# Vector products of q and k, weight splits and the tail of the projection rearranged in a graph attention kernel

## The chip, the cores and the metric

One core of one Trainium2 chip runs the whole kernel in one launch. The metric is the device time of that launch in microseconds (us), the median of three runs. The profile is that of one further execution.

## The reference

Only what the kernel's first half computes matters here. There are N = 10,000 nodes with 512 features, E = 2,500 edges (`src`, `dst`) and 8 heads:

```python
x_norm = _layernorm(x, ln_g, ln_b)
q = (x_norm @ Wq + bq); k = (x_norm @ Wk + bk); v = (x_norm @ Wv + bv)
scores = einsum('ehd,ehd->eh', q[origin], k[destination]) * SCALE
ws = scores * edge_weights
e = exp(ws - segment_max(ws, origin)[origin])
att = e / (segment_sum(e, origin)[origin] + 1e-16)
values = segment_sum(att[:, :, None] * v[destination], origin).reshape(N, D)
x1 = _layernorm(x + x + (values @ W1 + b1) @ W2 + b2)
...
# then two graph convolutions of x1 over the same edges, (h + x1) * 0.5, and a last layernorm
```

## The kernel before

The kernel projects edge ends and not nodes. It runs in stages. Between two stages stands a barrier of all engines (`end_part`), so a stage begins when the slowest engine has ended the one before. Products in 32 bits are made of three: each operand is split into a high part (a copy rounded to the matrix format, mostly by ScalarE) and a low part (what is left, mostly by VectorE), and `product` (L184 to L191) runs 12 matmuls of 128x512 for one tile.

**Preparation** (to 49 us) loads and splits the weights of q, k and v, counts which nodes are used (`place_i`, semaphore `c_pos`), makes the sort keys, gathers the first four tiles and turns the first one.

**Projection** (`project_*`, 20 tiles of 125 edges, in the order of the edge list). For a tile GpSimd gathers the two ends' rows (`fetch`, L266, four buffers), VectorE takes mean and variance (`stats` L362, `moments`), ScalarE the deviation, VectorE normalises (`norm` L383), TensorE turns the tile (L181), ScalarE copies the high part (`high` L316, L317), VectorE the low one (`low` L391), and TensorE makes q, k and v (36 matmuls, L190). VectorE adds the biases (`q_rows` L405, `k_rows` L410, `v_rows` L418), GpSimd multiplies q by k (`multiply` L275), VectorE sums by head (`scores` L426) and weighs (`weigh` L432), and GpSimd writes the tile's rows to `by_src` at their rank in the sorted list (`send_row` L281). ScalarE finds the ranks by comparing each tile's key with all 2,500 keys, twice a tile (L330). GpSimd also writes the list `order` of all nodes in 79 indirect DMAs of 128 numbers (`send_places` L297), about four in each step. Each engine has its own order of the parts of a step, written out by hand in its `step`; on VectorE it is

```python
at(v_rows, a.later(-1)); at(stats, a.later(3)); at(moments, a.later(3)); at(norm, a.later(2)); at(q_rows, a)
at(reciprocal, a.later(3)); at(place, a.later(1)); at(low, a.later(1)); at(scores, a.later(-1)); at(weigh, a.later(-1)); at(k_rows, a)
```

and on GpSimd `multiply` of the tile before, `fetch` of the tile four ahead, `send_row` of the tile before, and then the step's share of `send_places`. An engine runs its list in order, so a part that waits holds up all that stand behind it.

**Scores** (L814 to L1026) begins after a barrier that comes when all rows are written. SyncE loads the sorted rows' fields back (`near`). TensorE turns W1 (`turn_w1` L979), and b1 times W2 follows (L993). ScalarE and VectorE split W1, ScalarE and GpSimd split W2, W01 and W11 (`high`, `low` L855). The list of keys is turned by TensorE to lie along one partition (L1004), copied out, and compared with itself shifted by one to give the flags that say where a run of equal sources begins (`same`, `gap`). Then the scores are turned (L1012), and two scans over 2,500 elements (L949, L951) give each run's maximum; they are turned back (L1025). In between TensorE forms W1 times W2 (`product_w12` L986, four times 12 matmuls).

**Attention** (to 555 us) reads the rows of v back and forms values, x1 and two products in 20 tiles; GpSimd first reads `filler` from `order` (`fetch_fillers` L787). The two convolutions and the output follow.

## Time and profile before

| | |
|---|---|
| median of three runs | 1191.68 us |
| lowest, highest | 1190.36, 1195.01 us |
| the profiled execution's own time | 1195.54 us |
| its span, first to last instruction | 1193.8 us |
| TensorE, VectorE, ScalarE, GpSimd busy | 1042.4, 788.6, 547.7, 765.4 us |
| mean granted TensorE clock | 0.948 of full speed |

Busy times are sums over the span; the stages have different limits, so a change in one stage is read from that stage's own rows. PE is TensorE, PEld its weight loads, DVE VectorE, ACT ScalarE, POOL GpSimd, SP SyncE. A bracket after a row says how long the engine sat idle before it, and what released it.

### The profile page before, as it was taken

The numbers are of one execution on the slowest core, as the hardware profiler recorded it, in microseconds if no ns is written. First come the engines' busy times: TensorE is split into PE (matmuls) and PEld (weight loads), VectorE is DVE, ScalarE is ACT, GpSimd is POOL, SyncE is SP. The second block draws the span as 40 slices with busy tenths as digits, with TensorE's granted clock in tenths as the row PEclk, the third lists the DMA queues.
The fourth block names the chain that finished last, engine by engine and source line by source line (L and its number), as shares of the span: only waits on it lengthen the run. The fifth ranks groups of instructions, "written<-read, shape, count | busy, mean of one in ns | idle before, by whom it ended". The sixth has DMA issues, their size and how long they took to land. (4 is left out here: it accounts for less than half of the span.)

```text
span 1193.8 us, 15605 instructions
## 1 busy us (share of the span) xinstructions
PE 1042.4 (87%) x4756; PEld 799.3 (67%) x4756; DVE 788.6 (66%) x1813; ACT 547.7 (46%) x916; POOL 765.4 (64%) x751
## 2 busy tenths in 40 slices
PE   4599888967589999895899999999999998999984
PEld 2387666756468878784677777777777666776762
DVE  7666666647766666743577877555567766688883
ACT  3365455613244444332354445444444345577752
POOL 5267888743677767763556657666566585488872
PEclk9799999988699999897899999999999999999997
DMA  8432222111253346312546533322244586667771
GB/s 261 133 104 79 79 64 67 62 36 39 44 89 98 89 116 193 97 54 78 175 133 193 168 133 91 100 82 82 87 127 153 190 269 221 201 186 220 244 261 68
DMA packets 91958, 154.28 MB, mean 129 GB/s; under 512 B 36562, under 2 KB 36812, under 8 KB 91626
## 3 DMA queue, kind: packets, MB, share of 16 engines
q0 software_dynamic: 36912, 77.95, 22.2%
q1 hardware_dynamic: 53600, 72.84, 18.6%
q10 hardware_dynamic: 1364, 2.50, 0.8%
q8 instruction: 39, 0.64, 0.2%
q14 instruction: 43, 0.35, 0.1%
HBM read 102.07 MB, written 67.95 MB: 142 GB/s over the span
## 5 line engine op out<-in xcount | busy, mean ns | idle before, releaser
L190 PE MATMUL n_mm<-w_slot_hi,n_hi 128*128 128x512 f32 (+2 forms) x276 | 115.1, 417 | 1.1 <-DVE n_lo L2246 1.1
L190 PE MATMUL n_mm<-w_slot_lo,n_hi 128*128 128x512 f32 (+2 forms) x276 | 109.1, 395 | 0.0
L190 PE MATMUL n_mm<-w_slot_hi,n_lo 128*128 128x512 f32 (+2 forms) x276 | 109.0, 395 | 0.0
L1609 POOL DMA_INDIRECT out<-n_s,node_of x39 | 40.5, 1040 | 95.7 <-ACT n_s L1680 67.7
L330 ACT ACTIVATE waste<-key_row,key_col 125x2500 bf16<-125x2500 f32 x40 | 94.7, 2368 | 5.7 <-PEq L160 5.7
L297 POOL DMA_INDIRECT order<-node_i,place_i x79 | 77.5, 982 | 24.1 <-issue 24.1
L190 PE MATMUL n_mm<-w_dense_hi,n_hi 128*128 128x512 f32 x196 | 87.7, 447 | 3.6 <-DVE n_h L1734 3.6
L190 PE MATMUL n_mm<-w_dense_lo,n_hi 128*128 128x512 f32 x196 | 78.6, 401 | 0.0
L190 PE MATMUL n_mm<-w_dense_hi,n_lo 128*128 128x512 f32 x196 | 78.4, 400 | 0.0
L1603 POOL TENSOR_TENSOR n_xs<-n_xs,half_c 128x512 f32<-128x512 f32 (+1 forms) x55 | 71.3, 1297 | 2.6 <-DMA n_xs<-in_x,node_of 1.4
L266 POOL DMA_INDIRECT xg<-in_x,edge_i x40 | 44.5, 1112 | 39.8 <-issue 38.0
L1984 POOL DMA_INDIRECT g_pair<-z_rows,dplace x40 | 43.3, 1082 | 35.5 <-issue 28.6
L1642 ACT ACTIVATE n_rs<-n_mv,eps 128x1 f32<-128x1 f32 (+1 forms) x59 | 17.3, 293 | 104.5 <-DVE n_mv L1699 104.2
L1652 ACT ACTIVATE n_x<-n_xs,n_rs 128x512 f32<-128x512 f32 (+1 forms) x59 | 48.1, 816 | 32.6 <-DVE n_rs L1711 32.6
L1717 DVE TENSOR_TENSOR n_lo<-n_tp,n_hi 128x512 fp32r<-128x512 f32 (+1 forms) x59 | 40.5, 687 | 33.5 <-ACT n_hi L1660 32.6
L2203 DVE SCALAR_TENSOR_TENSOR res<-dst_sum,neigh_b 126x512 f32<-126x512 f32 x40 | 27.6, 690 | 52.4 <-issue 32.2
L1597 POOL DMA_INDIRECT n_xs<-in_x,node_of x51 | 51.4, 1007 | 15.0 <-issue 14.7
L190 PEld LDWEIGHTS n_mm<-w_slot_hi,n_lo 128*128 128x128 f32 (+2 forms) x276 | 51.4, 186 | 13.1 <-issue 0.2
L190 PEld LDWEIGHTS n_mm<-w_slot_hi,n_hi 128*128 128x128 f32 (+2 forms) x276 | 51.7, 187 | 11.1 <-DVE n_lo L2246 1.3
L190 PEld LDWEIGHTS n_mm<-w_slot_lo,n_hi 128*128 128x128 f32 (+2 forms) x276 | 51.9, 188 | 9.7 <-issue 0.2
L190 PEld LDWEIGHTS n_mm<-w_dense_hi,n_hi 128*128 128x128 f32 x196 | 37.8, 193 | 27.5 <-issue 20.2
L1441 DVE TENSOR_TENSOR a_lo_x<-a_tp_x,a_hi_x 128x500 fp32r<-128x500 f32 x20 | 13.6, 680 | 62.4 <-ACT a_hi_x L1326 62.4
(401 smaller groups left out, 3390.8 us busy)
## 6 DMA issues: line engine op xcount, KB each, us to landing
neigh<-res SPq DMA_DIRECT2D x60, 256.0 KB, 2.9
x_src<-x SPq DMA_DIRECT2D x20, 256.0 KB
z_rows<-z SPq DMA_DIRECT2D x20, 256.0 KB, 2.9
z_rows<-res SPq DMA_DIRECT2D x20, 256.0 KB, 2.3
n_xs<-x_src SPq DMA_DIRECT2D x20, 256.0 KB, 3.9
x_mid<-n_x SPq DMA_DIRECT2D x19, 256.0 KB, 2.3
m_mid<-n_h SPq DMA_DIRECT2D x19, 256.0 KB, 3.5
n_xs<-x_mid SPq DMA_DIRECT2D x19, 256.0 KB, 3.0
```

The source lines that it names most:

```text
L190: last = nc.tensor.matmul(bank[0:m, :], a[:, k, 0:m], b[:, k, :], start=(n == 0), stop=(n == 3 * KC - 1))
L266: pool.indirect_dma_start(xg[j][b4][:, :], None, x, bass.IndirectOffsetOnAxis(ap=edge_i[:, j, a.t:a.t + 1], axis=0), bounds_check=bound["N ...
L297: pool.indirect_dma_start(order, bass.IndirectOffsetOnAxis(ap=place_i[:, t:t + 1], axis=0), node_i[:, t:t + 1], None, bounds_check=bound[" ...
L330: nc.scalar.activation(waste[:, j, :], key_row[:, j, :], ACT.Sign, scale=-1.0, bias=key_col[:, j, bass.ds(a.t, 1)], accum_out=sums[:, j, b ...
L1597: self.pool.indirect_dma_start(xs[b][0:m, :], None, x, bass.IndirectOffsetOnAxis(ap=node_of[0:m, c:c + 1], axis=0), bounds_check=self.node ...
L1603: nc.gpsimd.tensor_tensor(xs[b][0:m, :], xs[b][0:m, :], half_c[0:m, :], ALU.add).then_inc(n_y, 1)
L1609: self.pool.indirect_dma_start(out, bass.IndirectOffsetOnAxis(ap=node_of[0:m, c:c + 1], axis=0), s2[c % NS][0:m, :], None, bounds_check=se ...
L1642: nc.scalar.activation(rs[0][b][0:m, 0:1], mv[0][b][0:m, 1:2], ACT.Sqrt, bias=eps[0:m, 1:2]).then_inc(n_dev1, 1)
L1652: nc.scalar.activation(x1s[c % 8][0:m, :], xs[c % NX][0:m, :], ACT.Identity, scale=rs[0][b][0:m, 1:2], bias=rs[0][b][0:m, 2:3])\
L1717: nc.vector.tensor_tensor(lo1[b][:, :, 0:m], chunks(tp1[:, :], m), hi1[b][:, :, 0:m].bitcast(F32), ALU.subtract)\
L1984: pool.indirect_dma_start(g[b][0:TC, :], None, z_rows if s.first else z2_rows, bass.IndirectOffsetOnAxis(ap=dplace[:, 2, t:t + 1], axis=0) ...
L2203: nc.vector.scalar_tensor_tensor(res[b][0:TC, :], sum_ps[t % NSUM][0:TC, :], 1.0 if s.first else 1.0 / 3.0, neigh_b[0:TC, s.c0:s.c0 + D], ...
```

## The change

- The product of q and k of all 20 tiles goes from GpSimd to VectorE, at the head of VectorE's step; `scores` follows it at once. VectorE's other parts are put in another order (`low` ahead of `norm`, `place` last), and ScalarE's `high` goes ahead of `deviation` and the ranks.
- GpSimd gathers five tiles ahead, and writes the first 16 of the 79 parts of `order` in the preparation, the other 63 in the projection.
- The splits of W01 and W11 go from the scores stage into the projection, a quarter of a weight a step (ScalarE high, VectorE low, steps 3 to 7 and 11 to 15). The turn and the split of W1, b1 times W2 and the biases follow the projection's loop in the same stage; W1's parts lie in the buffers of the projection's own parts.
- SyncE, and no longer GpSimd, waits for the last rows, and loads `near` before the barrier.
- In the scores stage the flags come from one test of neighbouring keys in column form (`again`), and are turned together with the scores, in one set of 20 transposes of 41 columns. The list of keys along one partition, which the attention needs, is turned later, between the products of W1 and W2. Only W2 is split here (ScalarE, GpSimd).
- `fetch_fillers(0)` goes to the end of GpSimd's list in the scores stage, and `fetch_fillers(1)` into the second step of the attention.

```diff
+        hi, lo = ([[w1_parts.enter_context(nc.sbuf_tensor(f"p_{n}{j}_{b}", [P, KC, P], F32R, side="right")) for b in range(2)]
+                   for j in range(2)] for n in ("hi", "lo"))
+        w1t = [[hi[m % 2][m // 2], lo[m % 2][m // 2]] for m in range(KC)]
...
+        FIRST, LISTS = 16, NC - 16
...
             def project_gpsimd(pool, ahead):
...
-                def multiply(a):
-                    b = a.buf()
-                    pool.wait_ge(p_k, a.t + 1)
-                    if not a.early(2):
-                        pool.wait_ge(p_sc, a.t - 1)
-                    nc.gpsimd.tensor_tensor(qk[b][:, :], qs[b][:, :], ks[b][:, :], ALU.mult).then_inc(p_qk, 1)
...
                 def step(a):
-                    at(multiply, a.later(-1))
-                    at(fetch, a.later(4))
+                    at(fetch, a.later(5))
                     at(send_row, a.later(-1))
...
                 def step_all(a):
                     step(a)
-                    if 0 <= a.c < ET - 2:
-                        send_places(NC * a.c // (ET - 2), NC * (a.c + 1) // (ET - 2))
-                pool.wait_ge(c_pos, 1)
+                    if 0 <= a.c < ET - 1:
+                        send_places(pool, FIRST + LISTS * a.c // (ET - 1), FIRST + LISTS * (a.c + 1) // (ET - 1), bound["N"])
+                fetch(Tile(None, 4, UN, ET))
                 tiles(pool, step_all, ET, UN, after=1)
-                for b4 in range(4):
-                    pool.wait_ge(sent_row[b4], 16 * (ET // 4))
                 pool.wait_ge(c_list, 16 * NC)
...
             def project_scalar(act, ahead):
...
+                def high_weight(i, k):
+                    if k == 0:
+                        act.wait_ge(w_raw_in, 16 * i + 16)
+                    nc.scalar.activation((dense1_w, conv1_w)[i][0][:, k, :], raw[1][:, k, :], ACT.Copy).then_inc(w_dh, 1)
...
                 def step(a):
+                    at(high, a.later(1))
                     at(deviation, a.later(3))
+                    for i, first in enumerate(FIRST_W):
+                        if first <= a.c < first + KC:
+                            high_weight(i, a.c - first)
                     at(rank_src, a.later(1))
-                    at(high, a.later(1))
                     at(rank_dst, a.later(1))
...
                 tiles(act, step, ET, UN)
+                for m in range(KC):
+                    high_w1(m)
 
             def project_vector(dve, ahead):
...
+                def multiply(a):
+                    b = a.buf()
+                    dve.wait_ge(p_k, a.t + 1)
+                    if not a.early(2):
+                        dve.wait_ge(p_sc, a.t - 1)
+                    nc.vector.tensor_tensor(qk[b][:, :], qs[b][:, :], ks[b][:, :], ALU.mult).then_inc(p_qk, 1)
...
                 def step(a):
+                    at(multiply, a.later(-1))
+                    at(scores, a.later(-1))
                     at(v_rows, a.later(-1))
                     at(stats, a.later(3))
                     at(moments, a.later(3))
+                    at(weigh, a.later(-1))
+                    at(low, a.later(1))
                     at(norm, a.later(2))
                     at(q_rows, a)
                     at(reciprocal, a.later(3))
+                    for i, first in enumerate(FIRST_W):
+                        if first <= a.c - 1 < first + KC:
+                            low_weight(i, a.c - 1 - first)
+                    at(k_rows, a)
                     at(place, a.later(1))
-                    at(low, a.later(1))
-                    at(scores, a.later(-1))
-                    at(weigh, a.later(-1))
-                    at(k_rows, a)
...
                 tiles(dve, step, ET, UN, after=1)
+                for m in range(KC):
+                    low_w1(m)
+                biases()
...
                 tiles(pe, step, ET, UN)
+                pe.wait_ge(p_lo, ET)
+                pe.wait_ge(p_q, ET - 1)
+                pe.wait_ge(p_k, ET)
+                pe.wait_ge(w_early, 48)
+                for m in range(KC):
+                    turn_w1(m)
+                for k in range(KC):
+                    last = nc.tensor.matmul(qkv[1][1][:, :], b1_col[:, k:k + 1].to_broadcast([P, P]), raw[0][:, k, :],
+                                            start=(k == 0), stop=(k == KC - 1))
+                last.then_inc(w_cmm, 1)
...
                     nc.gpsimd.iota(key_row[:, 1, :].bitcast(I32), [[1, E]], base=-CENTRE, channel_multiplier=0).then_inc(number_made[1], 1)
+                    pool.wait_ge(c_pos, 1)
+                    send_places(pool, 0, FIRST, pool.to_reg(N - 1))
...
+                    sp.wait_ge(w_dl, KC)
+                    sp.dma_start(raw[1][:, :, :], weight_rows(w11)).then_inc(w_raw_in, 16)
+                    for b4 in range(4):
+                        sp.wait_ge(sent_row[b4], 16 * (ET // 4))
+                    for rows in PARTS:
+                        sp.dma_start(near[rows, :, :], by_src[:, WS:ROW].rearrange("(t p) f -> p t f", p=T)[rows, :, :]).then_inc(s_in, 16)
...
+                pool.wait_ge(s_hi, 1)
+                for k in range(KC):
+                    last = nc.gpsimd.tensor_tensor(w2_parts[1][:, k, :], w2_rows[:, k, :], w2_parts[0][:, k, :].bitcast(F32), ALU.subtract)
+                last.then_inc(s_lo, 1)
+                pool.wait_ge(s_pick, 5)
+                fetch_fillers(pool, 0, pool.to_reg(N - 1))
...
+                nc.vector.tensor_scalar(field[:, :, GAPS:WIDE], again[:, :].rearrange("p (t o) -> p t o", o=1).to_broadcast([T, ET, R]),
+                                        1.0, -GAP, ALU.subtract, ALU.mult).then_inc(s_f9, 1)
+                places()
                 dve.wait_ge(s_t, 1)
-                nc.vector.tensor_copy(key9.rearrange("r (b c) -> r b c", b=NB)[:, 0:3, :], wide_keys[:, 0:3, :]).then_inc(s_ev, 1)
...
+                nc.vector.tensor_copy(gap[:, 1:E + 1].rearrange("r (b c) -> r b c", b=NB), wide_gaps).then_inc(s_gap, 1)
+                dve.wait_ge(s_gap, 2)
+                dve.wait_ge(s_val, 1)
+                nc.vector.tensor_tensor_scan(run[:, :], gap[:, 0:E], top[:, :], 0.0, ALU.add, ALU.max).then_inc(s_run, 1)
...
+                pe.wait_ge(s_f9, 4)
+                for t in range(ET):
+                    last = nc.tensor.transpose(wide_at(t, WIDE), field[:, t, :], ident[0:T, 0:T])
+                last.then_inc(s_t, 1)
+                pe.wait_ge(s_lo, 1)
+                product_w12(0)
+                product_w12(1)
+                pe.wait_ge(s_gap, 2)
+                pe.wait_ge(s_val, 1)
                 for t in range(ET):
                     last = nc.tensor.transpose(wide_at(t, T), near[:, t, SRC - WS:SRC - WS + 1].to_broadcast([T, T]), ident[0:T, 0:T])
                 last.then_inc(s_t, 1)
...
+                pe.wait_ge(s_keys, 1)
                 product_w12(2)
                 product_w12(3)
```

## Rows read from the trace of the kernel before

**Rows 1.** Busy time by stage: stretch, length, engines, granted clock, DMA share, GB/s.

```profile
49.90:255.90 206.00, 189.79 (x872) 149.94 (x872) 131.98 (x316) 117.67 (x135) 154.44 (x149) 0.98 0.27 83
...
267.06:309.86 42.80, 28.79 (x140) 23.56 (x140) 31.88 (x39) 15.95 (x25) 16.04 (x17) 0.82 0.12 28
309.86:555.50 245.64, 224.73 (x1040) 180.16 (x1041) 152.16 (x347) 93.67 (x181) 166.12 (x183) 0.94 0.37 99
```

**Rows 2.** Busy time in the projection, from transpose to transpose of TensorE.

```profile
54.29:63.49 9.20, 9.20 (x45) 7.47 (x44) 6.22 (x16) 6.55 (x11) 5.97 (x7) 1.00 1.05 383
...
sum 186.68, PE 170.50 PEld 134.75 DVE 121.08 ACT 109.86 POOL 142.12; mean PE 28.42 PEld 22.46 DVE 20.18 ACT 18.31 POOL 23.69
```

**Rows 3.** Waits in the projection: us in total, times, longest.

```profile
DVE st L362 <- DMA xg<-in_x,edge_i: 25.4, 27, 2.3
...
PE p_q L190 <- DVE p_lo L391: 16.2, 12, 2.4
```

**Rows 4.** GpSimd's list in order of time, one step: start, us, instruction, idle before.

```profile
87.51 1.33 POOL L275 TENSOR_TENSOR qk<-qs,ks 125x512 f32<-125x512 f32 x1
...
93.01 0.99 POOL L297 DMA_INDIRECT order<-node_i,place_i  x1 [0.31 <-issue]
...
97.85 1.28 POOL L275 TENSOR_TENSOR qk<-qs,ks 125x512 f32<-125x512 f32 x1
```

**Rows 5.** VectorE in the projection by line and form: count, busy us, mean ns.

```profile
L391 DVE TENSOR_TENSOR p_lo<-p_tp,p_hi 128x500 fp32r<-128x500 f32 x38 | 24.0, 675 | 15.2 <-ACT p_hi L317 15.2
...
L426 DVE TENSOR_REDUCE score<-qk 125x8 f32<-125x512 f32 x20 | 13.6, 680 | 11.6 <-POOL qk L275 11.6
```

**Rows 6.** The tile `row`: ns min/median/max of an operation, and its DMAs' landing.

```profile
L421 DVE COPY row<-edge_f x20: 153/158/1960, 61.6 to 256.6; 125x3 f32<-125x3 f32 x20
...
DMA to landing us min/median/max: 2.7/3.1/5.3
```

**Rows 7.** The preparation in order of time, GpSimd's gather and VectorE's `place_i`.

```profile
13.88 1.65 POOL L266 DMA_INDIRECT xg<-in_x,edge_i  x1 [0.30 <-issue]
...
22.65 0.24 DVE L648 TENSOR_TENSOR place_i<-run_alone,valid 128x79 int32<-128x79 f32 x1
```

**Rows 8.** The projection's end in order of time, VectorE, GpSimd and SyncE.

```profile
258.50 0.17 DVE L432 SCALAR_TENSOR_TENSOR row<-score,attr_s 125x8 f32<-125x8 f32 x1
...
259.43 1.00 POOL L281 DMA_INDIRECT by_src<-row,rank_i  x1 [1.69 <-DVE row L432]
...
267.06 1.67 SPq L835 DMA_DIRECT2D src_fields<-by_src  x2
```

**Rows 9.** TensorE in the scores stage, in order of time.

```profile
270.55 4.15 PE L993 MATMUL two_bank<-w_raw,b_col 128*128 128x512 f32 x8
280.27 0.61 PE L999 MATMUL three_bank<-own,ident 125*125 125x20 f32 x2 [5.57 <-DVE own L932]
...
281.13 4.43 PE L1004 MATMUL wide<-ident,src_fields 125*125 125x125 f32 x20
...
287.46 2.29 PE L1012 MATMUL wide<-ident,m_all 125*9 125x125 f32 x20 [1.56 <-DVE m_all L939]
289.51 0.47 PE L986 MATMUL one_bank<-w_hi,w1t_hi 128*128 128x512 f32 x1
...
295.08 0.39 PE L986 MATMUL wide<-w_hi,w1t_hi 128*128 128x512 f32 x1
...
303.31 2.34 PE L1025 MATMUL three_bank<-ident,top 9*125 9x9 f32 x20 [2.63 <-DVE top L951]
```

**Rows 10.** The other engines in the scores stage, in order of time.

```profile
292.52 5.35 DVE L949 TENSOR_TENSOR_SCAN m_all<-gap,val 9x2500 f32<-9x2500 f32 x1
...
308.80 0.18 DVE L970 TENSOR_SCALAR prev_key<-prev_key 125x21 f32<-125x21 f32 x1
...
273.54 5.31 POOL L855 TENSOR_TENSOR w_lo<-w_raw,w_hi 128x512 fp32r<-128x512 f32 x4 [5.54 <-ACT w_hi L868]
...
289.79 2.25 ACT L887 ACTIVATE val<-wide 9x2500 f32<-9x2500 f32 x1 [3.20 <-PE wide L1012]
```

More of the change, by code:

```diff
@@ L216, in build, with send_places @@
         ones, before = sb("ones", [P, P]), sb("before", [P, P])
+        node_i, place_i = sb("node_i", [P, NC], I32), sb("place_i", [P, NC], I32)
+        c_list, s_in = nc.alloc_semaphore("c_list"), nc.alloc_semaphore("s_in")
+        near = sb("src_fields", [T, ET, FIELDS])
+        FIRST, LISTS = 16, NC - 16
+        def send_places(pool, first, end, bound):
+            for t in range(first, end):
+                alone(pool)
+                pool.indirect_dma_start(order, bass.IndirectOffsetOnAxis(ap=place_i[:, t:t + 1], axis=0), node_i[:, t:t + 1], None,
+                                        bounds_check=bound, oob_is_err=False).then_inc(c_list, 16)
         with ExitStack() as ph:
@@ L975, in wide_at @@
                     return banks[0:n, t // QT, (t % QT) * T:(t % QT + 1) * T]
-                def turn_w1(m):
-                    for k in range(KC):
-                        last = nc.tensor.transpose(turned[m][:, P * k:P * (k + 1)], w1_rows[:, m, P * k:P * (k + 1)], ident[:, :])
-                    last.then_inc(s_w1t, 1)
                 def product_w12(m):
@@ L988, in product_w12 @@
                     last.then_inc(s_w12, 1)
-                for m in range(KC):
-                    turn_w1(m)
-                for k in range(KC):
-                    last = nc.tensor.matmul(two[:, :], b1_col[:, k:k + 1].to_broadcast([P, P]), stage[0][:, k, :],
-                                            start=(k == 0), stop=(k == KC - 1))
-                last.then_inc(s_cmm, 1)
                 pe.wait_ge(s_own, 2)
@@ L1000, in _ @@
                 nc.tensor.matmul(three[0:T, 440:440 + ET], turn0[:, :], own[:, 1:ET + 1], start=False, stop=True).then_inc(s_next, 1)
-                pe.wait_ge(s_in, MOVED)
-                pe.wait_ge(s_w1l, KC)
+                pe.wait_ge(s_own, 3)
+                nc.tensor.matmul(three[0:T, 400:400 + ET], before[0:T, 0:T], again[:, :], start=True, stop=True)
+                nc.tensor.matmul(three[0:T, 420:420 + ET], ones[0:T, 0:T], again[:, :], start=True, stop=True).then_inc(s_rank, 1)
+                pe.wait_ge(s_f9, 4)
[7 more added lines that the diff above has]
+                pe.wait_ge(s_val, 1)
                 for t in range(ET):
@@ L1005, in _ @@
                 last.then_inc(s_t, 1)
-                pe.wait_ge(s_own, 3)
-                nc.tensor.matmul(three[0:T, 400:400 + ET], before[0:T, 0:T], again[:, :], start=True, stop=True)
-                nc.tensor.matmul(three[0:T, 420:420 + ET], ones[0:T, 0:T], again[:, :], start=True, stop=True).then_inc(s_rank, 1)
-                pe.wait_ge(s_f9, 3)
-                pe.wait_ge(s_ev, 2)
-                for t in range(ET):
-                    last = nc.tensor.transpose(wide_at(t, R), field9[:, t, :], ident[0:T, 0:T])
-                last.then_inc(s_t, 1)
-                pe.wait_ge(s_lo, 1)
-                product_w12(0)
-                pe.wait_ge(s_cev, 1)
-                product_w12(1)
-                pe.wait_ge(s_ev2, 1)
+                pe.wait_ge(s_keys, 1)
                 product_w12(2)
@@ L1234, in step @@
                     at(fetch_x, a.later(2))
+                    if a.c == -1:
+                        fetch_fillers(pool, 1, bound["N"])
                     if a.c == 11:
@@ L1272, in step @@
                             look(t)
-                fetch_fillers(pool, 0, bound["N"])
                 clear_lists()
-                fetch_fillers(pool, 1, bound["N"])
                 find_nodes(0)
```

162 lines of the change are left out of this document (65 added, 97 removed).

## Prediction

> **What bounds the kernel now.** I read the busy time by stage first. The reader is to see that the time before 310 us falls into stretches with different limits: a projection of 206.0 us in which TensorE is busy 189.8, a gap from 255.9 to 267.06 in which it does nothing, a scores stage of 42.8 us in which it is busy 28.8, and then the attention [rows 1]. The change touches these three; the attention's 245.6 us and the 638.3 us behind it (1193.8 less 555.5) keep their work.
>
> Then the projection, tile by tile, from one transpose of TensorE to the next. From the transpose of tile 1 (54.29 us) to that of tile 19 there are 18 steps and 186.68 us. The first is 9.20 us long with TensorE busy throughout at the full clock (2.4 GHz) [rows 2]; four more, three right behind it and the last, are the same, so 13 steps share 140.6 us, 10.82 us each. What holds those 13 is found by the waits. TensorE waits for the low parts, VectorE for gathered rows (25.4 us, 27 times) [rows 3], ScalarE's high parts and GpSimd's product (15.2 and 11.6 us) [rows 5]. Behind the gathers stands GpSimd's own list: in one step from product to product it takes 10.34 us and waits for nothing but its own issues, with four parts of `order` at 1.29 us (0.99 and 0.30 of issue) [rows 4]. On average a step has 79/18 = 4.4 such parts, so 10.34 + 0.4 x 1.29 = 10.8 us: just the measured step. So GpSimd sets the pace, through the gathers, and TensorE's 9.21 is the floor below it.
>
> Last, the transition in order of time. VectorE ends the last weights at 258.67, GpSimd sends the last rows at 259.43, and the next stage starts at 267.06 [rows 8], when the fields are only then asked for. In the scores stage TensorE's pieces stand one behind another with other engines' copies and scans between them [rows 9, 10].
>
> **The projection.** GpSimd's step loses the product (1.33) and, with 63 parts over 19 steps (3.3 for 4.4), 1.1 x 1.29 = 1.4 us: 10.8 - 1.3 - 1.4 = 8.1 us [rows 4], below 9.21. Gathering one tile further ahead gives each gather a step more; it waits only for the norm of a tile that VectorE finished a step earlier.
>
> VectorE gets the product. The trace has no product on VectorE; the nearest row is the sum by head over the same 125x512, 0.68 us [rows 5]. Its bounds are 0.6, the same row less the overlap of neighbours, and 1.31, what GpSimd takes; I take 0.68, as engine and shape are those of the row. VectorE had 121.08/18 = 6.7 us of work a step [rows 2]; with the product 7.4, and in the eight steps with a weight's quarter (0.68 again) 8.1: 1.1 us below 9.21. Those quarters are costed at nothing for that cover; without it they are 8 x 0.68 = 5.4 us. ScalarE's 117.67 us over 20 steps are 5.9 a step [rows 1], so a quarter there fits too.
>
> The order inside the step decides whether the low parts come in time. From the start of a step TensorE makes q (12 matmuls, 2.8 us at 5.57 us for 24 [rows 9]) and turns the next tile (1.0, what is left of 9.21 after 36 matmuls, rounded up); ScalarE now takes the two high copies at once (1.2, an estimate from VectorE's two low ones, which are of that shape and 0.68 each [rows 5]), then VectorE the two low ones, 1.3. That is 6.4 us with gaps, 2.8 before TensorE needs them. What is ahead of them in VectorE's list (product, sum, v's rows, statistics, weights, about 4.2) starts with q and k of the tile before, which are there. Queued behind the wait for the high part are the norm, q's and k's rows: the norm's tile is turned a step later, and q and k have two banks each. So TensorE is late for nothing and the 13 steps go to 9.21: 13 x (10.82 - 9.21) = **-20.9 us**. Bounds: -20.9 (TensorE can't go faster) and -10 (if VectorE's list, not TensorE, sets 9.8 a step).
>
> VectorE's copy at L421 shows what leaves besides: 0.158 us in the median, 1.960 at most [rows 6], the long ones while GpSimd multiplies. The Trainium skill, "SBUF — State Buffer", section "Who interferes with whom", says that a copy in VectorE's two-port mode and a GpSimd instruction shut each other out for its whole length, and that a VectorE instruction with two inputs in SBUF is held up by a GpSimd one that reads SBUF. By that the new product is free of it here, but the scores stage is not: there GpSimd still splits W2, in four pieces of 5.31/4 = 1.33 us [rows 10], just when VectorE copies fields and flags. With one such wait, which is in the sum below, that costs 0.7; if by the rule each of the three late copies waits for a piece, it is about 2 more, and the forecast would be 1158.
>
> **The preparation.** The 16 parts of `order` start when `place_i` is done (22.9 us [rows 7]) and take 16 x 1.29 = 20.6 us: done at 43.5, before the stage ends at 49.9 [rows 1]. Cost nothing, hidden by VectorE's last norms and keys; bound +5 (rival C).
>
> **The tail and the barrier.** From the last v product (255.9) to the next stage it was 11.16 us. After: v's rows and the weights need 1.2 us (the product no longer stands between), GpSimd starts the rows 0.76 later (258.67 to 259.43 [rows 8]), the landing takes 3.1 in the median and 5.3 at most [rows 6], SyncE issues the fields in 1.67 [rows 8], and a barrier takes 0.9 (VectorE's last instruction at 308.98, the stage at 309.86 [rows 1, 10]): 7.6 to 9.8. Beside it TensorE turns W1 and makes b1 times W2, at most 4.15 for the latter [rows 9], 2 for the former (16 transposes like the 20 that took 2.29), and VectorE's biases 1.5 (three instructions, an estimate from 0.68 for 512 elements): 8.5 with the barrier. I take 8.7: **-2.5**, bounds -3.6 and 0. The fields are then in about 0.8 us after the stage's start.
>
> **The scores stage**, from its start, along TensorE. Flags ready at 3.7: fields 0.8, two small matmuls 0.9 (280.27 to 281.13), five short VectorE instructions of 0.2 to 0.3, the wait of 0.7 above. Twenty transposes of scores with flags: the trace has 4.43 and 2.29 for twenty [rows 9]; after TensorE's idle time I take the long one: 8.1. GpSimd's low part of W2 is done by then (at most 2.25 for ScalarE's high part, like its copy of 2,500 elements, and 5.31 [rows 10]: 7.6). Two products, 5.57 [rows 9]: 13.7. The keys' transposes, 2.3: 16.0. ScalarE's copy of them, 2.25 [rows 10]: 18.4. Two products: 24.0. The scans run beside: 8.1 + 2.25 for the copy of the flags (priced like ScalarE's copy of 9x2500) + 2 x 5.35 [rows 10] = 21.1, so TensorE is later than they by 3 us. Turning back, 2.34 [rows 9]: 26.5. VectorE's end was 3.3 (305.65 to 308.98), of which some was waiting for GpSimd's split of W11, which is gone: 2.9. Barrier 0.9: 30.3 for 42.8, **-12.5**. Bounds: 27.5 (short transposes, no wait) and 35.9 (the last two products at the lower clock of 1.2 GHz, twice as long, 5.6 more).
>
> **The attention.** GpSimd saves four fetches before its first gather. VectorE's first use waits for the attention's product, and no row of before has it wait for that gather; cost 0, bounds -2 and 0.
>
> **The sum.** -20.9 - 2.5 - 12.5 = -35.9 us. Against the profiled execution's own 1195.5 us that is 1159.6; that execution stands 3.9 above the median of the three runs, 1191.7, so in their scale 1155.8: **1156 us**.
>
> **Rivals.**
> - A, the forecast: 1156, own range 1149 to 1163. For it: GpSimd's list accounts for the whole step, and five steps already run at 9.2.
> - B, VectorE takes GpSimd's place as the projection's bound, at about 9.8 a step: 18 x 0.6 = 11 more, 1167. For it: a list in order with waits in six places, filled to 8.1 of 9.21. Against: 2.8 us of slack on the low parts.
> - C, the 16 early parts of `order` last longer. In the preparation a gather of GpSimd took 1.65 beside VectorE's work [rows 7]; at 1.65 + 0.30 each they end at 54.1, 5 late: 1161. The Trainium skill, same page, section "A bandwidth-pool intuition that's wrong (but worth ruling out)", has such a stall as GpSimd waiting for the shared port to write descriptors. Against: VectorE mostly scales weights then, and beside its work of the projection a part took 0.99 [rows 4].
> - D, the scores stage gains half: TensorE sits idle between its pieces and stays at the lower clock for all four products, 11 more: 1167. For it: the stage's clock was 0.82 [rows 1].
> - E, slower: VectorE's new list, its own port waits and semaphores bring the projection's step above 11.2 us: 18 x (11.2 - 9.21) = 35.8 eats the whole gain, and each further 0.1 costs 1.8; at 11.9 a step 1204. Against: VectorE's busy 7.4 to 8.1 would have to grow by half.
> - F, the gathers' transfers, not GpSimd's list, are late, so that the projection keeps its step, and the transition's 15 go to new waits: 1191. Against: the sum of GpSimd's list leaves no room for it.
>
> **How the numbers follow.** Chances: A 0.66, B 0.13, C 0.07, D 0.08, E 0.03, F 0.03. About 0.5% (6 us) is what a measurement of this kernel can tell from no change: faster is A to D, 0.94; same F, 0.03; slower E, 0.03. The range holds A to D with the bounds: down to 1145 (all lower bounds: -3.6, -15.3 and -2 for the attention are -41.8, 1150, and 5 for rows that I price too high), up to 1171 (B with the upper bound of the tail, 2.5).
>
> **What would show it.** Right: transposes 9.2 us apart in all 18 steps, no wait of TensorE for the low parts, none of VectorE for gathers; the product at 0.68; the last v product at 235; the scores stage's start near 244 and the attention's near 274. Wrong: steps of 9.5 to 10 with VectorE busy nearly throughout (B); a projection that starts after 50 (C); products of W1 and W2 with twice the spacing (D); GpSimd late with gathers (F).

## Result and profile after

The changed kernel took 1155.24 us in the median of four runs (1152.84 to 1157.30), the kernel before 1192.8 beside it (1190.36 to 1195.01): a ratio of 0.968, 95% interval 0.966 to 0.971. The forecast was 1156 with a range of 1145 to 1171. The profiled execution took 1156.0 us, with a span of 1153.9, against 1193.8 before: 39.9 us less.

The busy time by stage, as in [rows 1] (stretch, length, then TensorE, its weight loads, VectorE, ScalarE, GpSimd, granted clock, DMA share, GB/s):

```profile
0.00:51.80 51.80, 21.16 (x76) 10.31 (x76) 37.31 (x83) 11.12 (x19) 38.19 (x42) 0.83 0.55 170
51.80:237.50 185.70, 185.44 (x874) 150.18 (x875) 141.06 (x345) 122.02 (x143) 118.10 (x114) 0.99 0.31 99
237.50:245.20 7.70, 5.21 (x25) 2.95 (x23) 4.83 (x11) 2.06 (x4) 0.97 (x1) 1.00 0.31 50
245.20:275.45 30.25, 23.99 (x116) 20.00 (x116) 21.42 (x30) 10.68 (x13) 19.11 (x13) 0.80 0.03 1
275.45:515.00 239.55, 222.04 (x1040) 177.83 (x1040) 150.28 (x347) 94.17 (x181) 160.64 (x179) 0.95 0.38 101
515.00:1153.90 638.90, 578.66 (x2628) 435.35 (x2628) 432.34 (x1023) 309.85 (x556) 409.81 (x374) 0.97 0.49 160
```

Against the spans before [rows 1, 8], the preparation is 1.9 us longer, the projection to its last v product 20.3 shorter (206.0 to 185.7), the tail 3.5 (11.16 to 7.70), the scores stage 12.55 (42.80 to 30.25), and the attention 6.1 (245.64 to 239.55). The rest is 0.6 longer. These are the 39.9 us. The forecast had 0, -20.9, -2.5, -12.5 and 0. (The table's cut at 51.80 is 0.2 us early: TensorE's first load of the projection is at 52.02.)

**The projection.** From the transpose of tile 1 to that of tile 19, 18 steps, against the 186.68 us of [rows 2]:

```profile
56.34:222.54 166.20, 166.20 (x793) 134.76 (x792) 130.91 (x323) 111.94 (x135) 110.18 (x107) 1.00 0.32 102
```

TensorE is busy for all of it at full clock: 9.23 us a step. The waits of the same stretch answer [rows 3] (us in total, times, longest):

```profile
ACT p_hi L317 <- PE p_tp L181: 51.9, 18, 3.3
DVE p_lo L407 <- ACT p_hi L318: 33.1, 18, 3.3
POOL by_src L291 <- DVE row L455: 27.9, 14, 4.1
```

The two of [rows 3], VectorE for gathered rows and TensorE for low parts, are gone. The other engines now wait for TensorE, directly or behind each other. VectorE's low part and product by line and form, against [rows 5]:

```profile
L407 DVE TENSOR_TENSOR p_lo<-p_tp,p_hi 128x500 fp32r<-128x500 f32 x38 | 24.1, 675 | 36.6 <-ACT p_hi L318 36.6
L444 DVE TENSOR_TENSOR qk<-qs,ks 125x512 f32<-125x512 f32 x20 | 13.8, 692 | 0.0
```

The product takes 0.692 us on VectorE, for 1.28 to 1.33 on GpSimd [rows 4], and VectorE idles 36.6 us ahead of the low parts, 1.9 a step.

**The preparation**, GpSimd's early parts of `order`, VectorE's wide key instruction and its first instruction of the next stage, in order of time:

```profile
23.70 2.75 DVE L734 SCALAR_TENSOR_TENSOR key_row<-node_row,key_row 125x2500 f32<-125x2500 int32 x1
24.61 2.75 POOL L228 DMA_INDIRECT order<-node_i,place_i  x1 [3.13 <-DVE place_i L714]
...
42.80 2.76 DVE L734 SCALAR_TENSOR_TENSOR key_row<-node_row,key_row 125x2500 f32<-125x2500 int32 x1
43.38 3.01 POOL L228 DMA_INDIRECT order<-node_i,place_i  x1 [0.30 <-issue]
...
47.98 0.97 POOL L228 DMA_INDIRECT order<-node_i,place_i  x1 [0.30 <-issue]
52.19 0.49 DVE L506 MEMSET row<- 32x524 f32 x1 [6.04 <-PEq L160]
```

The last part's issue ends at 48.95, and TensorE's first load of the next stage comes 3.1 us later. VectorE, done at 46.15, idles 6.04 at the barrier.

**The tail**, against [rows 8]:

```profile
239.11 3.60 PE L556 MATMUL p_k<-w_raw,b_col 128*128 128x512 f32 x8
239.25 0.97 POOL L291 DMA_INDIRECT by_src<-row,rank_i  x1 [5.67 <-DVE row L455]
242.06 1.70 SPq L822 DMA_DIRECT2D src_fields<-by_src  x2
243.82 0.42 DVE L476 TENSOR_SCALAR neigh_b<-neigh_b 128x512 f32<-128x512 f32 x1
```

The last rows leave at 239.25, the fields are asked for at 242.06, and VectorE's last bias ends at 244.24, the last of all; the stage follows 0.96 later.

**The scores stage**, TensorE in order of time, against [rows 9]:

```profile
247.88 4.37 PE L1017 MATMUL wide<-ident,m_all 125*41 125x125 f32 x20
252.50 0.79 PE L1004 MATMUL one_bank<-w_hi,p_hi 128*128 128x512 f32 x1 [0.26 <-POOL w_lo L909]
...
258.50 2.34 PE L1025 MATMUL wide<-ident,src_fields 125*125 125x125 f32 x20
263.18 0.64 PE L1004 MATMUL wide<-w_hi,p_hi 128*128 128x512 f32 x1 [2.34 <-ACT m_all L927]
263.62 0.63 PE L1004 MATMUL wide<-w_lo,p_hi 128*128 128x512 f32 x1
...
270.53 2.35 PE L1033 MATMUL three_bank<-ident,top 9*125 9x9 f32 x20
```

and the other engines, against [rows 10]:

```profile
247.50 4.95 POOL L909 TENSOR_TENSOR w_lo<-w_raw,w_hi 128x512 fp32r<-128x512 f32 x4 [1.26 <-ACT w_hi L921]
...
255.07 5.35 DVE L971 TENSOR_TENSOR_SCAN m_all<-gap,top 9x2500 f32<-9x2500 f32 x1
255.85 5.66 POOL L858 DMA_INDIRECT filler<-order,filler_i  x1 [0.30 <-issue]
260.46 5.35 DVE L973 TENSOR_TENSOR_SCAN top<-gap,m_all 9x2500 f32<-9x2500 f32 x1
260.88 2.25 ACT L927 ACTIVATE m_all<-wide 125x2500 f32<-125x2500 f32 x1 [6.34 <-PE wide L1025]
261.81 5.09 POOL L858 DMA_INDIRECT filler<-order,filler_i  x1 [0.30 <-issue]
274.45 0.18 DVE L993 TENSOR_SCALAR prev_key<-prev_key 125x21 f32<-125x21 f32 x1
```

The order is the forecast's: TensorE sets the end, and the scans (done at 265.81) are 4.7 us ahead of the products (270.5). The last two products start after 2.34 us of idle time, and eight of their matmuls follow each other at 0.43 us, where full speed is 0.23; the granted clock of these 3.4 us is 0.53.

**The attention.** In the kernel before, VectorE's key test and GpSimd's four additions:

```profile
489.73 5.21 DVE L1373 TENSOR_SCALAR match<-m_all,src_fields 125x125 fp32r<-125x125 f32 x1
489.84 5.01 POOL L1231 TENSOR_TENSOR n_xs<-n_xs,half_c 128x512 f32<-128x512 f32 x4
```

The same in the changed kernel:

```profile
452.00 5.04 POOL L1240 TENSOR_TENSOR n_xs<-n_xs,half_c 128x512 f32<-128x512 f32 x4
455.34 1.79 DVE L1382 TENSOR_SCALAR match<-m_all,src_fields 125x125 fp32r<-125x125 f32 x1
```

The test takes 0.28 us in the median of its 20 tiles. Before, it met the additions at their start and lasted as long as all four (5.21); now it meets their end (1.79). Two of TensorE's steps there show the difference: 15.2 and 12.5 us before, 11.0 and 10.7 now, 6.0 together.

### The profile page after: what moved, and what is told of

Its sections match the earlier page's. It is cut to its first block and busy times, and to the rows that moved or that the text cites. A ratio compares the mean times of both kernels' runs of the same rounds, so it can differ in the third digit from the quotient of the medians.

```text
span 1153.9 us, 15608 instructions
## 1 busy us (share of the span) xinstructions
PE 1036.5 (90%) x4756; PEld 796.6 (69%) x4756; DVE 787.3 (68%) x1839; ACT 549.9 (48%) x916; POOL 746.8 (65%) x723
## 5 line engine op out<-in xcount | busy, mean ns | idle before, releaser
L228 POOL DMA_INDIRECT order<-node_i,place_i x79 | 85.2, 1078 | 26.9 <-issue 23.2
L331 ACT ACTIVATE waste<-key_row,key_col 125x2500 bf16<-125x2500 f32 x40 | 94.8, 2375 | 10.7 <-PEq L160 10.7
L1726 DVE TENSOR_TENSOR n_lo<-n_tp,n_hi 128x512 fp32r<-128x512 f32 (+1 forms) x59 | 40.6, 688 | 33.9 <-ACT n_hi L1669 32.8
L190 PEld LDWEIGHTS n_mm<-w_slot_hi,n_lo 128*128 128x128 f32 (+2 forms) x276 | 51.7, 187 | 12.9
L190 PEld LDWEIGHTS n_mm<-w_slot_hi,n_hi 128*128 128x128 f32 (+2 forms) x276 | 51.7, 187 | 11.4 <-DVE n_lo L2255 1.8
```

The lines of the kernel that those rows point to most:

```text
L190: last = nc.tensor.matmul(bank[0:m, :], a[:, k, 0:m], b[:, k, :], start=(n == 0), stop=(n == 3 * KC - 1))
L228: pool.indirect_dma_start(order, bass.IndirectOffsetOnAxis(ap=place_i[:, t:t + 1], axis=0), node_i[:, t:t + 1], None, bounds_check=bound, ...
L331: nc.scalar.activation(waste[:, j, :], key_row[:, j, :], ACT.Sign, scale=-1.0, bias=key_col[:, j, bass.ds(a.t, 1)], accum_out=sums[:, j, b ...
L1726: nc.vector.tensor_tensor(lo1[b][:, :, 0:m], chunks(tp1[:, :], m), hi1[b][:, :, 0:m].bitcast(F32), ALU.subtract)\
```

## Experiments

Each kernel is the changed one with one edit, unless it says "kernel before". Times are medians. They ran in three groups: experiments 1, 2, 5 and 9, the yardstick with 6 and 8, and 3, 4, 7 and 10; the kernel before took 1192.05, 1193.46 and 1192.8 us in them. Only experiments 6 and 8 share the yardstick's group; against the others it is as good as these three times agree, to 1.4 us.

**The changed kernel again**, no edit, as the yardstick of its group.

> The changed kernel itself, on the chip and with the rounds of the three that follow, to compare them with: 1155, within 2.

1154.42 us, ratio 0.968 [0.966, 0.969]. Its projection starts at 51.7 and its attention at 275.1, within 0.4 us of the first profile.

**1. The product back on GpSimd**, all else changed.

```diff
...
+                    nc.gpsimd.tensor_tensor(qk[b][:, :], qs[b][:, :], ks[b][:, :], ALU.mult).then_inc(p_qk, 1)
...
+                    at(multiply, a.later(-1))
                     at(fetch, a.later(5))
...
-                    nc.vector.tensor_tensor(qk[b][:, :], qs[b][:, :], ks[b][:, :], ALU.mult).then_inc(p_qk, 1)
...
-                    at(multiply, a.later(-1))
                     at(scores, a.later(-1))
```

> The changed kernel with one thing undone: the twenty products of q and k are on GpSimd again, at the head of its step; all else stays. Theory A (GpSimd's list alone sets the step): the list has 2 x 1.39 for the gathers, 1.30 for the rows, 3.3 x 1.29 for the list of nodes and 1.33 + 0.15 for the product, about 9.8 us a step for 9.23: 18 x 0.6 = 10 more, about 1166. Theory B (the product also closes a ring: product on GpSimd, sum by head and weights on VectorE, rows and list of nodes on GpSimd, next product): 1.4 + about 3.5 on VectorE + 1.3 + 4.3 = 10.5 a step, 23 more, about 1178. A rival that says the product's engine doesn't matter, since the new order of VectorE and ScalarE brought the gain: 1155.

1173.0 us, ratio 0.983 [0.981, 0.985]: 18 us of the gain are lost, between the two times expected. The 18 steps take 180.2 us. The first six are 9.2, the twelve behind them 10.4 in the mean. One of these on GpSimd, from product to product:

```profile
155.30 1.30 POOL L292 TENSOR_TENSOR qk<-qs,ks 125x512 f32<-125x512 f32 x1
...
160.38 1.00 POOL L298 DMA_INDIRECT by_src<-row,rank_i  x1 [1.21 <-DVE row L456]
...
165.24 1.32 POOL L292 TENSOR_TENSOR qk<-qs,ks 125x512 f32<-125x512 f32 x1
```

Its list with three parts of `order` takes 9.94 us, 1.21 of them a wait for the row that VectorE makes from this very product. And TensorE waits for VectorE to free v's only bank, by the waits of the 18 steps:

```profile
DVE score L450 <- POOL qk L292: 58.5, 17, 4.9
...
PE p_v L190 <- DVE row L442: 11.0, 12, 1.8
```

So a product on GpSimd closes a ring: GpSimd's list holds VectorE, and VectorE's row holds GpSimd.

**2. The kernel before with the product on VectorE**, ahead of `scores`, no other part moved.

```diff
...
-                    at(multiply, a.later(-1))
                     at(fetch, a.later(4))
...
+                    at(multiply, a.later(-1))
                     at(scores, a.later(-1))
```

> The kernel before with one part of the change alone: the product of q and k is made by VectorE, right before its sum by head; orders, gathers and the list of nodes stay as they were. If GpSimd's list sets the step, it falls from 10.82 to 10.82 - 1.33 - 0.15 = 9.3 us, next to TensorE's 9.21: 13 steps x 1.5 = 19 us less, about 1173. If the order of VectorE's and ScalarE's lists was what held TensorE (the low parts stand behind a wait for the ranks there), the step stays near 10.8 and the time near 1190.

1181.47 us, ratio 0.992 [0.989, 0.994]. The 18 steps take 179.3 us, 7.4 less than before, where the whole change saves 20.5. The waits of these steps:

```profile
POOL by_src L274 <- DVE row L431: 21.4, 8, 10.3
...
DVE st L354 <- DMA xg<-in_x,edge_i: 11.7, 13, 1.7
...
PE p_q L190 <- DVE p_lo L383: 10.7, 9, 2.5
```

GpSimd's list is 1.3 us a step shorter, but now it waits more for VectorE's rows, 21.4 us for 9.1 in the kernel before, up to 10.3 us at once, and the gathers stand in the same list. The product alone was worth about a third of the steps' gain. The median's 10.6 us are not all the product's: in the profiles the projection's stage is 6.5 us shorter (199.5 for 206.0) and the attention, which this edit does not touch, 4.3 (241.3 for 245.64). Its key test lasts 3.05 us here beside the same four additions:

```profile
479.84 3.05 DVE L1373 TENSOR_SCALAR match<-m_all,src_fields 125x125 fp32r<-125x125 f32 x1
```

**3. The old order of VectorE's and ScalarE's lists** (product at the head, but the low parts behind norm, q's rows and place; the high parts behind the first rank).

```diff
...
-                    at(high, a.later(1))
                     at(deviation, a.later(3))
...
                     at(rank_src, a.later(1))
+                    at(high, a.later(1))
                     at(rank_dst, a.later(1))
...
-                    at(scores, a.later(-1))
                     at(v_rows, a.later(-1))
...
-                    at(weigh, a.later(-1))
-                    at(low, a.later(1))
                     at(norm, a.later(2))
...
+                    at(place, a.later(1))
+                    at(low, a.later(1))
+                    at(scores, a.later(-1))
+                    at(weigh, a.later(-1))
                     at(k_rows, a)
-                    at(place, a.later(1))
```

> The changed kernel with the old order of two lists: on VectorE the low parts behind norm, q's rows and place (the product at the head, scores and weigh behind the low parts), on ScalarE the high parts behind the deviation and the first rank. The rest of the change stays: product on VectorE, gathers five ahead, weights' quarters. Theory L (the order of the lists is what the kernel before with the product on VectorE lacked): TensorE waits for the low parts again, steps of 10.0 to 10.4, so 18 x 0.8 to 1.2 = 14 to 21 us more, 1169 to 1176. Theory G (the gathers five ahead are what it lacked): steps stay at 9.23 and the time at 1155.

1157.82 us, ratio 0.971 [0.970, 0.973], some 3 us above the yardstick. The 18 steps take 169.92 us, 9.44 each: twelve are 9.23 to 9.30, one is 9.5, and five are 9.8 to 10.15. The order is worth 3.7 us in the steps, not 14 to 21.

**4. Gathers four tiles ahead**, as before.

```diff
...
-                    at(fetch, a.later(5))
+                    at(fetch, a.later(4))
...
-                fetch(Tile(None, 4, UN, ET))
                 tiles(pool, step_all, ET, UN, after=1)
```

> The changed kernel with gathers four tiles ahead as before, not five; nothing else differs. Theory G (a gather needs the further step): VectorE waits for gathered rows again, steps of 9.6 to 10.2, 1162 to 1173. Theory L (with GpSimd's list down to about 8 us a step it is ahead of TensorE anyway): steps 9.23, 1155, at most 2 us more at the projection's start.

1154.62 us, ratio 0.968 [0.965, 0.970], steps of 9.23. The fifth tile is worth nothing here. VectorE has no wait for gathers without it: GpSimd's list, by the forecast about 8 us a step, is ahead of TensorE anyway.

**5. The product three times on VectorE** (twice for nothing, 1.4 us a step more).

```diff
...
+                    for i in range(2):
+                        nc.vector.tensor_tensor(qk[b][:, :], qs[b][:, :], ks[b][:, :], ALU.mult).then_inc(p_more, 1)
+                        dve.wait_ge(p_more, 2 * a.t + i + 1)
```

> The changed kernel with each product of q and k made three times on VectorE, one after the other, 1.44 us more a step (2 x 0.72). In the trace of the changed kernel VectorE waits 36.6/19 = 1.9 us a step for ScalarE's high part, and TensorE waits for nothing. Theory (TensorE is the bound, VectorE has slack): the time stays at 1155, within 2. Rival (VectorE is already the bound in part): 18 x 1.44 = 26 more, 1181; half of it, 1168, if only some steps are filled.

1154.88 us, ratio 0.969 [0.967, 0.971], steps of 9.23 but for the first (9.53). VectorE has at least 1.4 us to spare in a step, as its 1.9 of idle time ahead of the low parts says. Rival B, VectorE as the bound, falls.

**6. Twelve, and no, early parts of `order`** instead of 16 (in the second kernel 0 stands for 12).

```diff
-        FIRST, LISTS = 16, NC - 16
+        FIRST, LISTS = 12, NC - 12
```

> The changed kernel with 12 for 16 parts of the list of nodes in the preparation, 67 for 63 in the projection. In the trace of the changed kernel the preparation's last part is issued until 48.95 and the next stage starts at 51.9, 3 us later, while VectorE had ended at 46.15. Theory (the barrier waits for the landing of GpSimd's last part): four parts less end 5 us earlier, at about 42.1 and landed at 45.5, so VectorE's end sets the barrier: 4 to 5 us less, about 1151. GpSimd's step grows by 0.3 to 8.4 us, still below 9.23. Rival (something else in the preparation, such as the larger kernel's code or the weights' loads, makes it longer): no change, 1155.

> The changed kernel with no part of the list of nodes in the preparation, all 79 in 19 steps of the projection (4.2 a step). GpSimd's list is then 2.8 + 1.3 + 4.2 x 1.29 = 9.5 us a step for TensorE's 9.23. Theory (the longer of the two lists sets the step, and the preparation gives back 4.5 us): 18 x 0.3 = 5 more and 4.5 less, about 1156. Rival (the waits for VectorE's weights come on top, 1.4 a step in the changed kernel): 18 x 1.2 = 21 more and 4.5 less, about 1171. If GpSimd's list has slack after all, 1151.

Twelve: 1151.8 us, ratio 0.966 [0.964, 0.967]. None: 1150.68 us, ratio 0.964 [0.963, 0.965]. VectorE's first instruction of the projection with twelve:

```profile
46.46 1.05 DVE L506 MEMSET row<- 32x524 f32 x2 [1.08 <-PEq L160]
```

and with none:

```profile
47.01 1.05 DVE L506 MEMSET row<- 32x524 f32 x2 [1.09 <-PEq L160]
```

VectorE waits 1.1 us at the barrier and not 6.0, so both stages start about 5 us earlier, and both keep steps of 9.23; with twelve, 4.4 us are still there at the attention's end (511.0 for 515.4). In the median they are 2.6 and 3.7 us under the yardstick. So the last four early parts cost time, and the projection's steps needed none. That holds although all 79 make GpSimd's list 9.5 us a step by the expectation's sum. The excess over 9.23 adds up to some 5 us in 18 steps, less than the lead of five tiles; that the lead hides it is argued, not shown.

**7. The fields loaded behind the barrier**, as before.

```diff
-                    for rows in PARTS:
-                        sp.dma_start(near[rows, :, :], by_src[:, WS:ROW].rearrange("(t p) f -> p t f", p=T)[rows, :, :]).then_inc(s_in, 16)
...
             block = ph.enter_context(nc.Block())
+            @block.sync
+            def _(sp):
+                for rows in PARTS:
+                    sp.dma_start(near[rows, :, :], by_src[:, WS:ROW].rearrange("(t p) f -> p t f", p=T)[rows, :, :]).then_inc(s_in, 16)
```

> The changed kernel with the load of the rows' fields taken back behind the barrier, at the head of SyncE's list in the scores stage; it still follows the last rows' landing. If the fields set the flags' time, the flags come about 2.4 us later (the load's 1.7 us of issue and a landing of about 3, less what the barrier gives back by not waiting for SyncE), and TensorE's first transposes with them: the products start 252.5 + 0 to 2.4, since GpSimd's low part of W2 sets them at 252.5 in the changed kernel; 1155 to 1158. If the barrier waited for SyncE's issue, up to 1.7 us come back and the time is 1154 to 1156.

1159.84 us, ratio 0.973 [0.972, 0.975], some 5 us above the yardstick and more than either theory had. The barrier doesn't come earlier (VectorE's biases set it). The fields arrive 3.6 us into the stage, and by then GpSimd splits W2:

```profile
247.02 5.01 POOL L912 TENSOR_TENSOR w_lo<-w_raw,w_hi 128x512 fp32r<-128x512 f32 x4 [1.26 <-ACT w_hi L924]
...
248.33 1.21 DVE L960 COPY own<-src_fields 125x20 f32<-125x20 f32 x1 [2.92 <-DMA src_fields<-by_src]
...
249.61 1.25 DVE L963 CAST m_all<-fill_place_i 125x20 f32<-125x20 int32 x1
...
250.96 1.19 DVE L967 TENSOR_SCALAR m_all<-again 125x180 f32<-125x180 f32 x1
```

Three small instructions take 1.2 us each, for 0.14, 0.18 and 0.25 in the changed kernel, where the fields arrive before GpSimd begins. The stage is 33.9 us for 30.25, which is 3.7 of the 5; where the rest goes is not shown.

**8. The keys' copy in two pieces**, so that the third product of W1 and W2 starts after the first.

```diff
-                nc.scalar.activation(key9.rearrange("r (b c) -> r b c", b=NB), wide_keys, ACT.Copy).then_inc(s_keys, 1)
+                keys_out = key9.rearrange("r (b c) -> r b c", b=NB)
+                for some in (slice(0, 2), slice(2, NB)):
+                    nc.scalar.activation(keys_out[:, some, :], wide_keys[:, some, :], ACT.Copy).then_inc(s_keys, 1)
```

> The changed kernel with ScalarE's copy of the 2,500 keys in the scores stage made in two pieces (two banks, then three), so that the last two products of W1 and W2 start after the first piece. In the changed kernel TensorE waits 2.34 us there and its first eight matmuls behind the wait are 0.43 us apart and not 0.23. Theory: the wait falls to about 1.1 and the clock may stay up: 1.3 to 3 us less, 1152 to 1154. Rival (the scans, which end 4.7 us ahead of those products, or another engine takes over): 1155.

1152.77 us, ratio 0.966 [0.964, 0.967]. The third product's first matmul:

```profile
261.17 0.51 PE L1006 MATMUL wide<-w_hi,p_hi 128*128 128x512 f32 x1 [1.09 <-ACT m_all L929]
```

TensorE idles 1.09 us instead of 2.34, the matmuls behind it run at full speed, and the stage is 27.2 us instead of 30.25: 1.25 from the wait and the other 1.8 from the clock. In the median only 1.65 us of the 3.05 show, and the two intervals overlap.

**9. Kernel before, the four additions one a tile**, as a test of the attention's gain.

```diff
-                    if a.c == 15:
-                        for c in range(EARLY_ADD):
-                            early_add(c)
+                    if 15 <= a.c < 15 + EARLY_ADD:
+                        early_add(a.c - 15)
```

> The kernel before, with one edit in the attention alone: the four early additions of half_c on GpSimd, which stand one behind another in the step of tile 15, are spread over the steps of tiles 15 to 18. In the trace of before VectorE's test of keys took 5.2 us where those four additions ran, in the changed kernel 1.8. If that wait is the 6 us by which the attention became shorter without any change of its work, this edit gives the kernel before 3 to 6 us: 1187 to 1190. If the attention's gain came from GpSimd's earlier fetches, it gives nothing: 1192.8.

1184.77 us, ratio 0.995 [0.993, 0.996]. VectorE's first instruction of the attention and of the stage behind it:

```profile
306.69 0.07 DVE L1365 MEMSET a_den_kept<- 125x8 f32 x1 [0.97 <-PEq L160]
...
546.70 2.11 DVE L2311 MEMSET res<- 32x512 f32 x4 [10.01 <-PEq L160]
```

The attention takes 240.0 us for 245.64, with none of the change made. That is about the changed kernel's 239.55. The longest key test is 1.97 us here, beside one addition.

**10. Three mends together**: 8 early parts, the copy of experiment 8, and the additions of experiment 9.

> The changed kernel with three mends: 8 and not 16 parts of order in the preparation, the keys' copy in two pieces so that the third product of W1 and W2 starts after the first piece, and the attention's four additions on GpSimd one a tile instead of four at once. If the three add up: 4.5 us for the earlier start of the projection, 2.5 for the copy, 1.5 for VectorE's key test (1.8 us beside the additions, 0.3 alone), 8.5 in all, so about 1146.5. If they don't add up, not under 1150.7, the best of them alone.

1148.0 us, ratio 0.962 [0.961, 0.963], the lowest median of the case, between the 1146.5 of three mends that add up and the 1150.7 of the best alone. Its stages:

```profile
45.65:239.25 193.60, 191.05 (x896) 153.40 (x896) 146.07 (x356) 124.08 (x147) 125.17 (x123) 0.99 0.30 97
239.25:266.95 27.70, 22.52 (x116) 18.88 (x116) 20.25 (x30) 10.75 (x14) 18.96 (x13) 0.84 0.04 1
266.95:507.00 240.05, 223.16 (x1040) 178.88 (x1041) 150.50 (x347) 94.28 (x181) 161.54 (x179) 0.95 0.38 101
```

The first two mends keep their worth (the projection starts at 45.65, and the scores stage takes 27.7). The additions bring nothing further: the attention is 240.05 for 239.55. Where the test already misses most of the four additions, apart or together is the same.

## Why the prediction was right, and where it was wrong

**The projection: the size was right, its account of the pace was not whole.** The forecast took the 18 steps to TensorE's floor, -20.9; they went there, -20.5, with a product of 0.69 for 0.68. Two of its signs, no wait of TensorE for low parts and none of VectorE for gathers, are as it said. But "GpSimd sets the pace, through the gathers" makes the product's move the cause. Experiment 2 shows that the move alone gives 7.4: GpSimd then waits for VectorE's rows, a wait that the step shown in [rows 4] did not have. The reading "just the measured step" was an average: the 13 steps run from 9.2 to 13.5 us, and three times in the 18 steps GpSimd waits for rows, 9.1 us in all. Experiment 1 shows that without the move the rest gives only 6.5 (186.7 to 180.2). The two ends of one ring must both be loosened. Of the other parts, the list order is worth 3.7 and the fifth tile and the early parts nothing, each taken out alone. The three can cover for each other, so these don't add up to the 13 us between experiment 2 and the change. Which pair of them makes the difference wasn't tried and stays open.

**VectorE's order** had the low parts ready "2.8 before TensorE needs them". In the changed kernel's step from 139.44 they end at 142.87 and TensorE's next q starts at 145.88, 3.0 us later; 1.4 us more a step (experiment 5) does no harm. But the old order costs 3.7 us and not the 14 to 21 that were expected (experiment 3). Rivals B, E and F fall with the 166.20 of 166.20.

**The preparation: wrong.** "Cost nothing, hidden by VectorE's last norms and keys" missed three things. The parts began at 24.61 and not at 22.9. Two of the 16 took 2.75 and 3.01 us instead of about 1, both beside VectorE's 2.75 us key instruction, 3.8 us in all. And the next stage begins 3.1 us after the last issue has ended. The last part lands at 50.1, 2.1 us after its issue began; GpSimd's drain, an instruction ahead of the barrier that the rows count as idle, is recorded to 51.15; the rest, 0.9, is a barrier. Whether the drain waits for the landing or has a length of its own no run separates. Experiment 6 prices the whole: a start about 5 us later than with twelve or none. That is rival C's amount and the forecast's own upper bound, and C's sign, a projection that starts after 50, was there, though the parts do not all last 1.65. The 1.9 us between the two profiles hides it: the same preparation that ended at 49.9 in the profile of before ended at 47.2 and 46.0 in those of experiments 2 and 9.

**The tail: -3.5 for -2.5**, inside its bound. The rows' way, priced at 7.6 us from the last v product, was 7.2 (SyncE's issue ends at 243.76, and 0.9 for the barrier). The way over TensorE and the biases set the end, at 7.7 for 8.5: b1 times W2 took 3.60 for 4.15, and W1's turn 1.7 for 2. The forecast had no term for what the trace of before records in the 11.16 us: GpSimd waited for the last rows to land (262.2), then drained from 262.59 to 266.17, 3.6 us, and only then the barrier followed. With the wait on SyncE the drain runs beside it and is recorded to 243.89, just ahead of the biases' 244.24. What the early load is worth stands in experiment 7: 3.7 us of the scores stage, 5 in the median.

**The scores stage: 30.25 for 30.3, of misses that cancel.** The forecast's own terms add up to 30.0; two sums were rounded up by 0.15 and 0.2. The flags' transposes started at 2.7 us of the stage, not after 3.7, because the fields were there when it began and no copy waited for GpSimd. VectorE's end took 1.7 us, not 2.9. The last two products took 7.35 for "two products: 24.0", that is 5.57: rival D's lower clock (1.2 GHz for 2.4) for eight matmuls, 1.8 us and not 11. The first two took 6.0 for the same 5.57. In between, GpSimd's low part of W2 held the first products (0.26 us), at 7.3 us of the stage where the forecast had it done at 7.6. That the sum came out is luck.

The forecast weighed the Trainium skill, "SBUF — State Buffer", section "Who interferes with whom", by which the late copies would each wait for a piece of GpSimd's split. The changed kernel's three were over before the split began at 247.50, so the forecast of 1158 did not come. Experiment 7 brings them into the split, and there the rule holds: 1.21, 1.25 and 1.19 us, about one piece (5.01/4 = 1.25) each. So the rule fits these copies; when they would come was what decided. The attention's 5.21 us test does not fit it: it lasted as long as four instructions of GpSimd, not one.

**The attention: wrong.** "Cost 0, bounds -2 and 0", and it was -6.1. The forecast looked only at what the change edits there. The gain comes from a collision on which no edit acts: a key test of 0.28 us that lasted 5.21 beside four additions. The earlier stages moved VectorE and GpSimd against each other, and experiment 9 gets the same stage time in the kernel before by spreading the additions. Experiment 2 gets 4.3 of it with the additions left as they were, by a shorter projection alone. So some 6 of the 37 us are luck, not the merit of the change's parts.

The missed gain (6) and the missed cost (5, by experiment 6) have opposite signs, and that 1156 met 1155.24 to 1 us is in part their cancelling. Of the profiled 39.9 us the forecast had 35.9: what differs is +1.9 in the preparation, +0.6 in the projection, -1.0 in the tail, -6.1 in the attention and +0.6 in the rest.

## What to carry to other kernels

Where two engines feed each other in every step, taking work from one moves the wait to the other: look at both waits before pricing a move by one engine's list, and take each part out alone, since here one part was worth nothing and another cost time. Ahead of a barrier, count an engine's last DMA beyond its issue (here 3.1 us to the next stage): put in the earlier stage only what a stage's slowest engine still covers. An instruction far above its median beside another engine's burst is worth a search in every stage: the 5.21 us here cost the kernel before some 6 us, to be had by moving three additions.

## What the runs showed of the hardware

- A DMA issue of GpSimd stood still beside VectorE's scans and its key instruction. Two issues of `filler` took 5.66 and 5.09 us beside the scans (median 1.28), each ending 1.1 us after the scan; two of `order` took 2.75 and 3.01 beside the key instruction (0.97 to 1.32 otherwise), ending 0.9 and 0.8 after it. In the traces of all the runs every issue over 2.5 us stands beside one of these; beside shorter instructions of VectorE the longest is 1.8. The Trainium skill, "SBUF — State Buffer", section "A bandwidth-pool intuition that's wrong (but worth ruling out)", has a DMA issue beside a VectorE copy wait until VectorE lets the shared port go. The wait of these rows is of that form, beside other instructions; that it is the port no run here shows. In the scores stage it cost nothing.
- Four additions of GpSimd in a row held a VectorE test of 0.28 us for all four (5.21), not for one.
- After 2.34 us without work TensorE's matmuls came 0.43 us apart for the next eight; after 1.09 us the first was 0.34 and the others 0.23 apart.
- GpSimd's drain at the end of the projection took 3.6 us in the kernel before, although the last rows had landed before it began (262.59 to 266.17, landing at 262.2).
